# Pair loop of an attention kernel: order of the weighted sums and the odd scores; gate logits by four products

**Profiler page.** One profiled execution on the slowest core, in us unless ns is written; L12 is line 12 of the kernel. 1 busy time (PEld: TensorE's weight loads), 2 busy tenths in 40 slices (PEclk: granted clock), 3 DMA queues, 4 the chain that ended last, 5 costly groups with the idle time before them and its releaser, 6 DMA issues. The chain is left out here.

```text
span 703.7 us, 25709 instructions
## 1 busy us (share of the span) xinstructions
PE 651.3 (93%) x9018; PEld 528.2 (75%) x9018; DVE 499.1 (71%) x1531; ACT 424.8 (60%) x1152; POOL 302.7 (43%) x550
## 2 busy tenths in 40 slices
PE   2979999999999999999998589978999999999996
PEld 2858888888888888888887478867777777777774
DVE  5736767767677677677676487556888888888873
ACT  3527777877787887788787266532444544454422
POOL 5113555443545433544433424122446544554433
PEclk9979999999999999999999699986999999999999
DMA  7062221211211211211200000000000000000000
GB/s 212 1 180 52 50 53 30 52 45 30 52 47 35 52 37 37 52 37 45 52 7 2 16 1 0 2 1 1 9 9 15 8 7 7 15 7 7 7 16 15
DMA packets 46561, 23.04 MB, mean 33 GB/s; under 512 B 20865, under 2 KB 46017, under 8 KB 46529
## 3 DMA queue, kind: packets, MB, share of 16 engines
q1 hardware_dynamic: 46464, 22.62, 11.9%
q0 software_dynamic: 64, 0.00, 0.1%
HBM read 20.51 MB, written 2.10 MB: 32 GB/s over the span
## 5 line engine op out<-in xcount | busy, mean ns | idle before, releaser
L572 ACT ACTIVATE PR<-SC,neg_max 128x257 f32<-128x257 f32 x256 | 127.3, 504 | 0.0
L631 DVE TENSOR_SCALAR_CACHE_REDUCE SC<-pb 128x257 f32<-128x257 f32 x256 | 97.9, 420 | 25.0 <-PE pb L796 25.0
L487 POOL COPY PL<-PR 128x4 f32<-128x4 f32 x64 | 12.3, 193 | 169.2 <-ACT PR L572 169.2
L796 PE MATMUL pb<-KR,QB 64*128 64x258 f32 x768 | 73.3, 294 | 0.3 <-DVE SC L631 0.3
L637 DVE COPY PTs<-pb 128x512 f32<-128x512 f32 x64 | 44.2, 691 | 41.0 <-PE pb L810 40.8
L810 PE MATMUL pb<-ident,PR 64*128 64x64 f32 x1024 | 57.9, 230 | 5.8 <-ACT PTs L579 1.4
L618 DVE TENSOR_TENSOR TR<-pb,TR 128x512 fp32r<-128x512 f32 x64 | 35.7, 557 | 35.1 <-ACT TR L542 34.9
L810 PEld LDWEIGHTS pb<-ident,PR 64*128 64x128 f32 x1024 | 45.3, 139 | 17.0 <-issue 14.2
L1493 ACT ACTIVATE weighted<-pb,gw 128x256 f32<-128x256 f32 x64 | 26.8, 473 | 50.9 <-PE pb L920 50.9
L796 PEld LDWEIGHTS pb<-KR,QB 64*128 64x128 f32 x768 | 55.7, 188 | 0.9 <-issue 0.8
L622 DVE SCALAR_TENSOR_TENSOR KR<-pb,bk,KR 128x512 fp32r<-128x512 f32 x64 | 47.7, 747 | 11.4 <-ACT KR L554 11.4
(11 more groups left out here) (246 smaller groups left out, 1854.8 us busy)
## 6 DMA issues: line engine op xcount, KB each, us to landing
CXl<-in_ctx_dram SPq DMA_DIRECT2D x64, 128.0 KB, 2.5
CXh<-in_ctx_dram SPq DMA_DIRECT2D x64, 64.0 KB, 2.4
X<-in_x_dram SPq DMA_DIRECT2D x4, 512.0 KB, 8.5
OT<-in_L_ffn_w_dram SPq DMA_DIRECT2D x16, 128.0 KB, 2.1
out_dram<-X SPq DMA_DIRECT2D x16, 128.0 KB, 1.7
QT<-n_L_ffn_w_shared_in_dram SPq DMA_DIRECT2D x1, 512.0 KB, 7.0
QT<-in_L_ffn_w_shared_dram SPq DMA_DIRECT2D x1, 512.0 KB, 7.4
wqraw<-in_L_xattn_Wq_dram SPq DMA_DIRECT2D x1, 256.0 KB, 3.7
```

Source lines behind the costliest of these rows:

```text
L572: nc.scalar.activation(PR[k][:, g, :], SC[k][:, g, :], ACT.Exp, bias=neg_max[k][:, g:g + 1], scale=-1.0, accum_out=sums[par][:, g, k:k + 1 ...
L631: nc.vector.tensor_scalar(SC[k][:, g, :], psS[r][:, 0:S], -CLAMP, CLAMP, ALU.max, ALU.min, accum_out=neg_max[k][:, g:g + 1]).then_inc(clip ...
L796: last = nc.tensor.matmul(psS[h][:, 0:SP_], q, KR[k][ROWS[h], c, kb, x, :], start=m == 0, stop=m == 2)
```

**Old kernel.**

| what | value |
|---|---|
| median of 3 runs | 700.62 us (698.43 to 700.99) |
| the profiled execution's own time | 706.08 us |
| span of the profiled execution | 703.7 us |
| TensorE (matmul) busy | 651.3 us, 93% |
| VectorE busy | 499.1 us, 71% |
| ScalarE busy | 424.8 us, 60% |
| GpSimd busy | 302.7 us, 43% |
| TensorE busy, 80 to 460 us | 361.0 of 380 us |
| TensorE busy, 480 to 700 us | 214.7 of 220 us |

**Reference program.**

```python
x = x + xattn(layernorm(x), ctx)      # 64 items of 32 queries; 257 context tokens of 192; 16 heads of 16
x = x + attn(layernorm(x))            # causal, with a linear decay, 16 heads
x = x + ffn(layernorm(x))
# xattn
k = (ctx @ Wk + bk); v = (ctx @ Wv + bv)
p = softmax(clip(q @ k.T * scale, -CLAMP, CLAMP))
out = (p @ v) @ Wo + bo
# ffn
shared = swiglu(fx @ w_shared_in) @ w_shared_out
probs = softmax(fx @ w_gate + gate_bias)          # 8 experts, the top 2 are kept
hid = swiglu(fx @ w1_shared)
routed = sum(wdense[:, e:e+1] * (hid @ w2[e]) for e in range(8))
```

**Modification.** In the pair loop the first item's weighted sum of pair p - 1 moves from between the two transpose phases of the second item to behind the context transposes, right ahead of the second item's weighted sum. The odd scores' first half now stands between the two transpose phases. In the last stage the high and the low part of the gate's weights lie side by side in one tile of 16 columns; high activations are multiplied with all 16 columns at once, low ones with the 8 high columns, and VectorE adds the two halves of the result before it adds the bias.

```diff
@@ -866,14 +866,15 @@
                             pe.wait_ge(pt_act, p * 2 - 1)
                             pe.wait_ge(pt_dve, p * 2 - 1)
                             transpose_weights(a - 1, 1, 0)
+                        scores(a + 1, 1, p, j, 0)
+                        if after(p, 0):
+                            transpose_weights(a - 1, 1, 1)
+                        if before(p, NP - 2):
+                            transpose_low(p + 2, j, i * LOADS + 2 * LOADS)
+                        if after(p, 0):
                             if j == 1:
                                 reach(pe, fin_step, i * 3)
                             weigh(0, 1 - j, 0 if j else 2)
-                            transpose_weights(a - 1, 1, 1)
-                        scores(a + 1, 1, p, j, 0)
-                        if before(p, NP - 2):
-                            transpose_low(p + 2, j, i * LOADS + 2 * LOADS)
-                        if after(p, 0):
                             pe.wait_ge(pt_act, p * 2)
                             pe.wait_ge(pt_dve, p * 2)
                             weigh(1, 1 - j, 1 if j else 3)
@@ -907,7 +908,7 @@
         AWh, AWl = sb("AWh", [P, 4, DC, D], f32r), sb("AWl", [P, 4, DC, D], f32r)
         WIh, WIl = sb("WIh", [P, DC, 2, 2 * HID], f32r), sb("WIl", [P, DC, 2, 2 * HID], f32r)
         WSh, WSl = sb("WSh", [P, DC, D], f32r), sb("WSl", [P, DC, D], f32r)
-        WGh, WGl = sb("WGh", [P, DC, E], f32r), sb("WGl", [P, DC, E], f32r)
+        WG = sb("WG", [P, DC, 2 * E], f32r)
         decay = sb("decay", [P, T])
         KTm = sb("KTm", [P, DC, TOK])
         V = OT[:].rearrange("p t c n -> p t (c n)")
@@ -939,7 +940,7 @@
         names = ("staged", "kb_ready", "s_done", "logit_ready", "nmax_ready", "shift_ready", "exp_done", "psum_ready",
                  "prec_ready", "prob_ready", "probT_ready", "pv_done", "even_ready", "both_ready", "o_hi", "o_lo",
                  "j_done", "x2_ready", "st_ready", "mv_ready", "ve_ready", "rs_ready", "xn_ready", "kt_done", "g_hi",
-                 "g_lo", "lg_done", "l_done", "lg_read", "gneg_ready", "gexp_done", "th_done", "half_ready",
+                 "g_lo", "lg_done", "l_done", "lg_read", "lg_ready", "gneg_ready", "gexp_done", "th_done", "half_ready",
                  "hid_ready", "grec_ready", "gprob_ready", "top_ready", "idx_ready", "idf_ready", "hot0_ready", "hot_ready",
                  "gw_ready", "m_done", "ht_hi", "ht_lo", "ex_done", "acc_chain", "weighted_ready", "pair_sum",
                  "pairs_ready", "tile_done", "stored", "row_added")
@@ -1172,7 +1173,7 @@
                             act.wait_ge(ws_in, 16)
                             nc.scalar.activation(WSh[:], ws_raw[:], ACT.Copy).then_inc(s_g_hi, 1)
                             act.wait_ge(wg_in, 16)
-                            nc.scalar.activation(WGh[:], wg_raw[:], ACT.Copy).then_inc(s_g_hi, 1)
+                            nc.scalar.activation(WG[:, :, 0:E], wg_raw[:], ACT.Copy).then_inc(s_g_hi, 1)
                         if last:
                             act.wait_ge(p_evac, 6)
                             stage(act, 0, 0)
@@ -1254,7 +1255,7 @@
                             dve.wait_ge(s_g_hi, 1)
                             nc.vector.tensor_tensor(WSl[:], ws_raw[:], WSh[:].bitcast(f32), ALU.subtract)
                             dve.wait_ge(s_g_hi, 2)
-                            nc.vector.tensor_tensor(WGl[:], wg_raw[:], WGh[:].bitcast(f32), ALU.subtract)
+                            nc.vector.tensor_tensor(WG[:, :, E:2 * E], wg_raw[:], WG[:, :, 0:E].bitcast(f32), ALU.subtract)
                             dve.wait_ge(dist_step, 5)
                             nc.vector.tensor_reduce(decay[:], dist[3][:].rearrange("p b k -> p k b"), AX.X, ALU.add)
 
@@ -1395,7 +1396,7 @@
             th, half, hid = sf("th", [P, 2, HID]), sf("half", [P, 2, HID]), sf("hid", [P, 2, HID])
             HTh = [sf(f"HTh{k}", [P, 2, DC, P], f32r) for k in range(2)]
             HTl = [sf(f"HTl{k}", [P, 2, DC, P], f32r) for k in range(2)]
-            lg, gexp, gprob, top8, hot0, hot = (sf(n, [P, E]) for n in ("lg", "gexp", "gprob", "top8", "hot0", "hot"))
+            lg, lgs, gexp, gprob, top8, hot0, hot = (sf(n, [P, E]) for n in ("lg", "lgs", "gexp", "gprob", "top8", "hot0", "hot"))
             gneg, gsum, grec, idf = sf("gneg", [P, 1]), sf("gsum", [P, 1]), sf("grec", [P, 1]), sf("idf", [P, E])
             idx = sf("idx", [P, E], mybir.dt.uint32)
             gw = [sf(f"gw{k}", [P, E]) for k in range(2)]
@@ -1570,8 +1571,10 @@
                         if hides(s):
                             wait(dve, "lg_done", s + 1)
                             wait(dve, "gexp_done", s)
-                            nc.vector.tensor_tensor(lg[:], psG[:, 0:E], gate_b[:], ALU.add).then_inc(F["lg_read"], 1)
+                            nc.vector.tensor_reduce(lgs[:], psG[:, 0:2 * E].rearrange("p (w e) -> p e w", w=2), AX.X, ALU.add).then_inc(F["lg_read"], 1)
                             wait(dve, "lg_read", s + 1)
+                            nc.vector.tensor_tensor(lg[:], lgs[:], gate_b[:], ALU.add).then_inc(F["lg_ready"], 1)
+                            wait(dve, "lg_ready", s + 1)
                             nc.vector.tensor_reduce(gneg[:], lg[:], AX.X, ALU.max, negate=True).then_inc(F["gneg_ready"], 1)
                         if attends(s):
                             turn(dve, u)
@@ -1663,7 +1666,10 @@
                             experts(s - 1, po, (0, 1))
                         if hides(s):
                             wait(pe, "g_lo", s + 1)
-                            split_mm(psG[:, 0:E], [((gh[:, c], gl[:, c]), (WGh[:, c], WGl[:, c])) for c in range(DC)]).then_inc(F["lg_done"], 1)
+                            for c in range(DC):
+                                nc.tensor.matmul(psG[:, 0:2 * E], gh[:, c], WG[:, c], start=c == 0, stop=False, skip_group_check=True)
+                                last = nc.tensor.matmul(psG[:, 0:E], gl[:, c], WG[:, c, 0:E], start=False, stop=c == DC - 1, skip_group_check=True)
+                            last.then_inc(F["lg_done"], 1)
                             wait(pe, "hid_ready", s * 2)
                             for a in range(2):
                                 split_mm(pb[:, 4 + a, :], [((gh[:, c], gl[:, c]), (WIh[:, c, a, :], WIl[:, c, a, :])) for c in range(DC)]).then_inc(F["l_done"], 1)
```

**Outcome.** The edit hardly moved the run time (-0.45%).

| what | before | after |
|---|---|---|
| median, 20 runs each | 699.81 us (697.58 to 705.37) | 696.80 us (693.67 to 699.47) |
| ratio after to before | | 0.9955, 95% interval 0.9937 to 0.9972 |
| span of the profiled execution | 703.7 us | 693.7 us |
| pair loop, first to last finish of a group | 315.7 us | 312.1 us |
| one pair without / with the finish of a group | 10.06 / 11.30 us | 9.97 / 11.13 us |

What follows compares the result with a forecast made beforehand. TensorE was taken to bound the pair loop: 0.23 us a pair saved, less a 0.1 to 0.25 us clip wait, left about 0.06 us, 2 us in all; the last stage counted nothing. Forecast 698.6 us, range 694.5 to 704.0.

Steps and rivals of the forecast that it cites:

- The first term: Pair loop, TensorE: moving the first weighted sum removes one excursion to 128 rows, 0.23 us a pair, about 7.1 us in 31.
- The second term: Pair loop: odd scores newly wait for VectorE's second clip of the even scores, 0.1 to 0.25 us a pair.
- The failed step: Pair loop: the saved excursion less the new clip wait leaves about 0.06 us a pair, 2 us.
- The reason given for the added work on VectorE: Last stage: the added small reduce falls into VectorE's 0.93 us wait for GpSimd's prob, so nothing is counted.
- The feared way to the other side: Pair loop: clip wait 0.40 us rather than 0.17, each pair 0.17 us longer, 706 us; slower by over 0.5%: chance 0.21.

**Why the prediction was right, and where its account was not.**

The prediction was a small gain of about 2 us. The medians differ by 3.0 us, and the main cause is the pair loop: with its reordering alone a pair took 9.96 us (11.13 where a group of items is finished) against 10.06 and 11.30 before. In the changed kernel it is 9.97 and 11.13 us, 0.09 and 0.17 us less than before. With the gate's change alone the pairs were unchanged and a tile of the last stage took 14.08 us against 14.05, so the gate gave nothing.

The first term was that one excursion of TensorE from 64-row to 128-row work goes away, at 0.23 us a pair. The direction was right and the size too small. Once both waits that the new order meets are shortened away (192 of 257 columns of one clip and half of one copy left out), the stretch from the odd item's first transposes to the next values takes 2.66 us against 2.97 before. That is 0.31 us, and the pair is 0.31 us shorter too (9.75 against 10.06). About half of it lies where the prediction did not look: two weighted sums in one run take 1.03 us where the two apart took 0.59 each, 0.15 us less. The rest of the stretch went from 1.79 to 1.63 us, 0.16 us where 0.23 was forecast. The TensorEngine Tiling (Array Packing) page of the Trainium skill says under Key Properties that changing the tiling mode drains TensorE. The traces fit that, with 0.39 us against 0.21 for eight transposes before the change of mode in the old kernel.

The second term was a new wait for the clip of the even scores, 0.1 to 0.25 us a pair, with 0.17 in the sum. It exists. With 192 columns of one clip left out, the scores followed the eight transposes after 0.24 us instead of 0.39, so it is 0.15 us.

The failed step is the one that closed the sum: that what is left after the clip's wait comes off the pair, with nothing else binding. It left out the second path to the second weighted sum. That path starts where TensorE ends the next pair's keys, ahead of the first transposes, and runs over ScalarE's copy of the keys, VectorE's key correction, VectorE's copy of the transposed weights and the sum. In the old order VectorE's and ScalarE's copies of the transposed weights (PTs) started together, 0.11 us after the eight transposes that they copy had ended by the trace (256.51 + 0.46), and the sum followed VectorE's by 0.14 us:

```profile
256.33 0.75 DVE L622 SCALAR_TENSOR_TENSOR KR<-pb,bk,KR 128x512 fp32r<-128x512 f32 x1 [0.35 <-ACT KR L554]
257.08 0.69 DVE L637 COPY PTs<-pb 128x512 f32<-128x512 f32 x1
257.07 0.60 ACT L579 ACTIVATE PTs<-pb 128x512 f32<-128x512 f32 x1 [0.19 <-PE pb L810]
```

In the new one the transposes are done earlier and ScalarE starts its copy at 264.09, but VectorE is still busy with the key correction, which starts at 263.52, and its copy starts right behind it at 264.18:

```profile
264.09 0.60 ACT L579 ACTIVATE PTs<-pb 128x512 f32<-128x512 f32 x1
```

With the clip shortened too VectorE's copy did not move, 1.46 to 1.47 us behind the first transposes with either clip, though ScalarE's then came 0.13 to 0.14 us earlier. So the copy takes 0.06 us of the gain now, and it would take everything that a shorter clip wins: with the clip shortened alone the pair stayed at 9.96 us, with the copy shortened alone it fell to 9.90, with both to 9.75. So 0.31 us of possible gain becomes 0.31 - 0.15 - 0.06 = 0.10 us, and 0.09 us is measured. The forecast of 0.06 us came near it by luck, because its errors nearly cancel: 0.08 us too little for the excursion, 0.02 us too much for the clip, and nothing for the copy, which takes 0.06 us.

The prediction also had one figure for all pairs. In every second pair TensorE makes the finish of a group of items, and it waits there for another key correction of VectorE. Ahead of that correction VectorE subtracts ScalarE's copy of the context transposes (TR) and waits for it. Before, in such a pair whose first transposes start at 244.22 us:

```profile
247.37 0.69 DVE L618 TENSOR_TENSOR TR<-pb,TR 128x512 fp32r<-128x512 f32 x1 [0.22 <-ACT TR L542]
248.78 0.65 PE L835 MATMUL pb<-PST,head_rows 128*64 128x256 f32 x4 [0.24 <-DVE KR L622]
```

After, in one whose first transposes start at 241.62 us:

```profile
244.60 0.69 DVE L618 TENSOR_TENSOR TR<-pb,TR 128x512 fp32r<-128x512 f32 x1
246.01 0.65 PE L835 MATMUL pb<-PST,head_rows 128*64 128x256 f32 x4 [0.17 <-DVE KR L622]
```

ScalarE starts its copy of the transposed weights 0.18 us earlier behind the first transposes (1.37 against 1.55 us), and what it does next comes as much earlier: the subtraction starts after 2.98 us instead of 3.15 and the finish after 4.39 instead of 4.56. From the start of the scores ahead of it to the finish it is 0.69 us instead of 0.77. This accounts for the 0.08 us by which these pairs gain more than the others. VectorE's own copy does not set it: with half of that copy left out it ended 0.26 us earlier, and these pairs still took 11.12 us. The mean of the two gains is about 0.13 us. The loop from its first to its last finish is 3.6 us shorter in the traces, where the prediction had 2 us.

For the last stage the prediction counted nothing, as TensorE waits there for VectorE and VectorE for GpSimd. The sum of it was right: the wait of TensorE for probT, which was too short to show before, stands in the trace after with 3.7 us in 12 tiles. The reason given for the added work on VectorE, that it vanishes in 0.93 us of idle time, held only in part. The change doesn't only add the small reduce of 0.17 us. It also turns the add of the bias from one operand in PSUM and one in SBUF into two in SBUF, and in four tiles in the middle of the stage this add of eight columns took 1.07 us instead of 0.17 and filled the idle time to the end; two more, one near each end of the stage, took 0.83 and 0.91 us. Those four tiles are 14.11 to 14.15 us long, and the others in the middle 14.07 to 14.09. The other five traces with the new gate show the same: over the middle twelve tiles of all six, the 24 with such an add are 14.10 to 14.17 us long, and of the 48 others 46 are 14.09 us or less and two 14.12. That costs about 0.2 us in the stage; it is read from the traces and was not tried by a run of its own.

The feared way to the other side, a clip wait of 0.40 us, didn't come: the scores started 0.06 us after the clip's end, so the signal and the weight load cost little behind it.

**What to carry to other kernels.**

When an engine looks saturated, list every path that ends at its next dependent instruction and note their distance, because a reordering gains only up to the next one; here 0.31 us a pair could be won on TensorE's own path, and the path over the clip and that over the copy, which end 0.15 and 0.21 us later, kept 0.21 us of that. To find such paths, shorten one suspect at a time and then both, with part of its work left out: a pair of edits that give 0.01 and 0.07 us alone and 0.22 us together says that they run side by side. Work between two groups that signal each other on the same engine is not free to move: the two groups of transposes put together took 0.85 us instead of 0.42.

**What the runs showed of the hardware that was not expected.**

VectorE's add of eight columns with both inputs in SBUF took 0.17 or 1.07 us, and what decided it was a hundredth of a microsecond. It is held when GpSimd's prob, which reads two SBUF tiles, has started first, as far as the trace can tell. VectorE and GpSimd of the changed kernel in a tile in which it was held:

```profile
561.72 0.17 DVE L1574 TENSOR_REDUCE lgs<-pb 128x8 f32<-128x16 f32 x1
561.92 1.07 DVE L1576 TENSOR_TENSOR lg<-lgs,gate_b 128x8 f32<-128x8 f32 x1
...
563.10 0.71 DVE L1016 STREAM_TRANSPOSE probT<-prob 128x512 f32<-128x512 f32 x1
...
561.91 1.05 POOL L1009 TENSOR_TENSOR prob<-expo,prec 128x512 f32<-128x512 f32 x1
```

and in the tile before it, in which it was not:

```profile
547.83 0.17 DVE L1576 TENSOR_TENSOR lg<-lgs,gate_b 128x8 f32<-128x8 f32 x1
...
548.95 0.71 DVE L1016 STREAM_TRANSPOSE probT<-prob 128x512 f32<-128x512 f32 x1 [0.76 <-POOL prob L1009]
...
547.84 1.08 POOL L1009 TENSOR_TENSOR prob<-expo,prec 128x512 f32<-128x512 f32 x1
```

In the first the add starts 0.01 us after prob and ends 0.03 us behind its end; in the second it starts 0.01 us before and is through in 0.17 us. The border is no sharper than the record: over the six traces with the new gate the 24 adds held for over 1 us started between 0.006 us before and 0.013 us after prob, and the 48 that were not held between 0.031 us before and 0.004 us after. In the kernel before, the same add had one operand in PSUM and took 0.15 to 0.17 us in all 16 tiles. The SBUF — State Buffer page of the Trainium skill says under Who interferes with whom that a VectorE instruction with two SBUF inputs contends with a GpSimd instruction that reads SBUF, and that the order of issue decides which one blocks. The traces agree, down to starts about 0.01 us apart.
